# Layer 2's context arrives transposed from memory instead of being transposed on TensorE

## The edit

The host hands over a second input, the context transposed to (64, 256, 128). SyncE loads 128 KB of it per element into a `crT` ring of two, three slots before it is read. `transpose_context` (two TensorE transposes per element) and `context_copy` (one ScalarE copy per element) are gone, with the waits on their semaphores. The load of plain `c_in` stays, since layer 0 normalises it.

```diff
-        crT = ring(5, "crT", [P, KT, P])
+        crT = ring(2, "crT", [P, KT, P])
...
+            def load_context(n):
+
+                after(sp, v_done[2], n - 1)
+                sp.dma_start(crT[n % 2][:, :, :], a["ctx_T"][n].rearrange("(t p) q -> p t q", p=P)).then_inc(crT_loaded[n % 2], 16)
+
...
                 if single(3, slot) is not None:
                     load_gate(single(3, slot))
+                if single(8, slot) is not None:
+                    load_context(single(8, slot))
                 n = single(1, slot)
                 if n is not None and n + 2 < B:
-                    sp.wait_ge(tc_done, n + 1)
                     sp.wait_ge(in_h_ready, n + 1)
                     sp.wait_ge(xb0_ready, n + 1)
                     load_inputs(n + 2)
...
-            def context_copy(n):
-                act.wait_ge(tc_done, n + 1)
-                after(act, v_done[2], n - 4)
-                nc.scalar.copy(flat(crT[n % 5][:, :, :]), Y1[:, 0:D]).then_inc(tc_copied, 1)
-
...
-                if task_i(slot + 1) is not None:
-                    context_copy(task_i(slot + 1))
...
                 if l == 2:
-                    pe.wait_ge(tc_copied, n + 1)
+                    pe.wait_ge(crT_loaded[n % 2], 16 * (n // 2 + 1))
...
-            def transpose_context(slot, n):
-                pe.wait_ge(xc_loaded[n % 2], 32 * (n // 2 + 1))
-                after_task(pe, att_copied, last(task_d, slot - 1))
-                for t in range(KT):
-                    last_op = nc.tensor.transpose(Y1[:, t * P:(t + 1) * P], c_in[n % 2][:, t * P:(t + 1) * P], ident)
-                last_op.then_inc(tc_done, 1)
-
...
             def attend(slot, n, l):
                 pe.wait_ge(v_copied[l], n + 1)
                 after_task(pe, att_copied, last(task_d, slot - 1))
-                if last(task_i, slot + 1) is not None:
-                    pe.wait_ge(tc_copied, last(task_i, slot + 1) + 1)
...
-                if task_i(slot + 1) is not None:
-                    transpose_context(slot, task_i(slot + 1))
...
+    give("ctx_T", np.asarray(inputs["ctx_1024"]).transpose(0, 2, 1))
```

More of the change, by code:

```diff
@@ L214, in build @@
         t0_done = sem("t0_done")
-        tc_done = sem("tc_done")
         t0_copied = sem("t0_copied")
-        tc_copied = sem("tc_copied")
         o_gated = sem("o_gated")
@@ L227, in build @@
         xc_loaded = sems("xc_loaded", 2)
+        crT_loaded = sems("crT_loaded", 2)
         gate_loaded = sems("gate_loaded", 5)
@@ L519, in gelu @@
                 last_op.then_inc((gelu_a_done, gelu_done)[half], 1)
-            context_copy(0)
             for slot in range(SLOTS):
@@ L736, in project_kq @@
                 if l == 2:
-                    pe.wait_ge(tc_copied, n + 1)
+                    pe.wait_ge(crT_loaded[n % 2], 16 * (n // 2 + 1))
                 y0_free(slot)
-                for c0, w, tile in ((0, w_q[l], src), (D, w_k[l], (cT, src, crT[n % 5])[l])):
+                for c0, w, tile in ((0, w_q[l], src), (D, w_k[l], (cT, src, crT[n % 2])[l])):
                     for m in range(KT):
@@ L747, in project_v @@
                 y2_free(slot)
-                src = (cT, xT[(slot - 1) % 2], crT[n % 5])[l]
+                src = (cT, xT[(slot - 1) % 2], crT[n % 2])[l]
                 for t in range(KT):
@@ L834, in fc2 @@
                     last_op.then_inc(fc2_done, 1)
-            transpose_context(-1, 0)
             for slot in range(SLOTS):
```

## The program it belongs to

```python
def reference(x, ctx, cond, ...):                 # x, ctx: (64, 128, 256); cond: (64, 256)
    # layer 0: cross attention, query from x, keys and values from the NORMALISED context
    xq, xkv = ada_ln(x, cond), ada_ln(ctx, cond)
    x = x + attend(xq @ Wq + bq, xkv @ Wkv + bkv) @ Wp + bp          # 16 heads of 16
    # layer 1: self attention with shift, scale and gate from cond
    x = x + g_sa * (attend((ln(x) * (1 + sc_sa) + sh_sa) @ qkv_w + qkv_b) @ sa_proj_w + sa_proj_b)
    # layer 2: cross attention, keys and values from the RAW context
    x = x + attend(ln(x) @ q_w + q_b, ctx @ kv_w + kv_b) @ ca_proj_w + ca_proj_b
    # MLP
    h = gelu((ln(x) * (1 + sc_ff) + sh_ff) @ fc1_w + fc1_b)
    return x + g_ff * (h @ fc2_w + fc2_b)
```

## The kernel as it stood

| | |
|---|---|
| median of 3 timed runs | 2010.69 us (2005.64 to 2013.23) |
| profiled execution, its own time | 2005.15 us |
| its span in the trace | 2003.1 us |
| TensorE matmul busy | 1871.7 us (93%) |
| VectorE busy | 1472.3 us (73%) |
| ScalarE busy | 1291.0 us (64%) |
| GpSimd busy | 568.9 us (28%) |
| mean granted TensorE clock | 0.976 |
| data moved by DMA | 198.04 MB, mean 99 GB/s |
| chain that ended last | PE 87%, DMA 4%, issue 4%, DVE 3%, ACT 1%, SPq 1% |

### Its profile

How to read it: one execution, slowest core, us unless ns; L and a number is a source line. 1 busy time by engine, 2 the same in 40 slices (tenths; PEclk the granted TensorE clock), 3 DMA queues, 4 the chain that set the end, 5 groups by cost and what they waited for, 6 DMA issues and landing times.

```text
span 2003.1 us, 61464 instructions
## 1 busy us (share of the span) xinstructions
PE 1871.7 (93%) x23882; PEld 1601.0 (80%) x23882; DVE 1472.3 (73%) x2584; ACT 1291.0 (64%) x2751; POOL 568.9 (28%) x973
## 2 busy tenths in 40 slices
PE   4589999999999999999999999999999999999986
PEld 3468888888888888888888888888888888888865
DVE  1368777777777777777877877878787878777652
ACT  0246666676666666667666767766776667666643
POOL 0123322333223223333322323233333333332210
PEclk9789999999999999999999999999999999999988
DMA  6233333333333323333332333333333333332210
GB/s 205 78 94 107 98 92 109 97 97 105 98 92 104 99 91 105 106 98 100 107 99 91 106 113 99 94 104 109 101 97 105 107 99 102 105 99 90 82 46 25
DMA packets 190590, 198.04 MB, mean 99 GB/s; under 512 B 49888, under 2 KB 173984, under 8 KB 190176
## 3 DMA queue, kind: packets, MB, share of 16 engines
q1 hardware_dynamic: 178016, 168.92, 27.8%
q0 software_dynamic: 12288, 25.19, 3.4%
HBM read 61.10 MB, written 11.80 MB: 36 GB/s over the span
## 4 chain that ended last, share of the span: by engine, by line
PE 87%; DMA 4%; issue 4%; DVE 3%; ACT 1%; SPq 1%; POOL 0%; ACTq 0%; DVEq 0%; POOLq 0%
PE ps_y L742 19%; PE ps_y L822 12%; PE ps_y L832 11%; PE ps_x L769 10%; PE ps_y L806 9%; PE ps_y L757 7%; PE ps_y L750 7%; PE ps_x L727 6%; DMA qp<-q 3%; PE ps_y L793 2%; PE ps_y L779 1%; DVE nm L593 1%; PE ps_x L688 1%; PE ps_y L787 1%; DVE rsum L585 1%
## 5 line engine op out<-in xcount | busy, mean ns | idle before, releaser
L593 DVE TENSOR_REDUCE nm<-ps_x 128x16 f32<-128x2048 f32 x192 | 440.0, 2292 | 123.4 <-PE ps_x L727 122.5
L499 ACT ACTIVATE prob<-ps_x 128x1024 f32<-128x1024 f32 x384 | 372.5, 1022 | 205.2 <-PE ps_x L769 205.1
L585 DVE RECIPROCAL rsum<-o_sum 128x256 f32<-128x256 f32 x192 | 334.7, 1743 | 18.9 <-DMA o_sum<-att 18.9
L431 POOL DMA_DIRECT2D o_sum<-att x192 | 111.0, 578 | 731.4 <-ACT o_sum L509 708.7
L491 ACT ACTIVATE q<-ps_y,cols 128x128 f32<-128x128 f32 x384 | 120.0, 364 | 262.9 <-PE ps_y L742 262.9
L822 PE MATMUL ps_y<-mlpT,w_fc 128*128 128x128 f32 x2048 | 263.2, 283 | 0.9 <-ACT mlpT L452 0.9
L822 PEld LDWEIGHTS ps_y<-mlpT,w_fc 128*128 128x128 f32 x2048 | 245.8, 197 | 9.3 <-ACT mlpT L452 1.3
L769 PEld LDWEIGHTS ps_x<-qp,kp 17*128 17x128 f32 x6144 | 193.8, 190 | 74.2 <-issue 74.1
L832 PE MATMUL ps_y<-w_fc,hT 128*128 128x256 f32 x1024 | 248.0, 386 | 1.9 <-ACT hT L517 1.4
L769 PE MATMUL ps_x<-qp,kp 17*128 17x128 f32 x6144 | 230.8, 288 | 10.3 <-DMA qp<-max_scratch 6.1
L742 PE MATMUL ps_y<-xT,w_q 128*128 128x128 f32 x1536 | 228.3, 293 | 3.2 <-ACT cT L452 2.3
(11 more groups left out here) (78 smaller groups left out, 2810.4 us busy)
## 6 DMA issues: line engine op xcount, KB each, us to landing
gate<-gates_scratch SPq DMA_DIRECT2D x64, 512.0 KB, 3.9
qp<-q SPq DMA_DIRECT2D x192, 128.0 KB, 2.1
kp<-k SPq DMA_DIRECT2D x192, 128.0 KB, 2.2
o_sum<-att POOLq DMA_DIRECT2D x384, 64.0 KB, 2.2
qp<-q SPq DMA_DIRECT2D x192, 112.0 KB, 2.3
kp<-k SPq DMA_DIRECT2D x192, 112.0 KB, 2.3
x_in<-in_x SPq DMA_DIRECT2D x64, 128.0 KB, 2.2
c_in<-in_ctx SPq DMA_DIRECT2D x64, 128.0 KB, 2.3
```

The source lines that it names most:

```text
L499: nc.scalar.activation(prob[:, :, 2 * e:2 * e + 2, :], x_of[:, :, 2 * e:2 * e + 2, :], ACT.Exp, scale=SCALE).then_inc(done[l], 1)
L585: nc.vector.reciprocal(flat(rsum[:, :, :]), o_and_sum[:, 1, :]).then_inc(sum_inverted[l], 1)
L593: nc.vector.tensor_reduce(nm[slot % 2][:, 0:H].rearrange("p (c g) -> p g c", g=G), x_of, AX.X, ALU.max, negate=True).then_inc(max_done[l], 1)
```

## On the chip

New time over old: 0.9957, so close to no change.

The changed kernel took 2000.53 us against 2008.08 us (medians of 11 runs each); the ratio is 0.9957, 95% interval 0.9938 to 0.9975: 5 to 12 us faster, where 14 us had been summed up. In a second group of runs it took 2002.99 us against 2006.39 us (12 and 35 runs), ratio 0.9982 (0.9964 to 1.0001): at most 7 us faster, and perhaps not at all.

A forecast was written before the change was run, and what follows sets the result against it. TensorE was taken to bound the slot with the second MLP product; 64 times 0.22 us of transposes, 14 us, came off 2010.7 us, with copy and transfer at nothing, giving 1996.7 us (most likely 1997, range 1988 to 2005 us).

The forecast's parts named there:

- The class called most likely: Whole kernel: faster by over 0.5%, chance 0.72; within 0.5% had 0.21, slower by over 0.5% had 0.07.
- The main cause of the gain: Slot with the second MLP product: removing two context transposes saves 0.22 us, 64 times, 14 us, all on the path.
- The transfer: Added 128 KB load per element: lands in 2.3 us, about 2 us to spare before the next query padding.
- The rival: Next scores: late 512 B rows or held SyncE delay padding, 64 times 0.4 us, about 2022 us; slower class 0.07.
- The copy on ScalarE: During the MLP product: removing 0.37 us per element is worth nothing by itself, as ScalarE need only finish the exponentials.
- the sum itself: Whole run: 2010.7 - 14 = 1996.7 us, 0.7% faster; dropped waits cost nothing in the steady state.
- shifts with the start: Next slot: the padding wait, 3.55 us DMA and 1.13 us issue, counts from slot start and swallows no saved time.

## Looking back

### Why the prediction was nearly right, and which step missed

The forecast was 1997 us, 0.7% faster; measured were 2000.53 us and 0.43% (0.25 to 0.62), which is inside its range of 1988 to 2005 us. The class called most likely, faster by over 0.5%, was just missed in that group, whose interval includes it, and missed again in a second group at 0.18% (0 to 0.36).

**The main cause of the gain** is the one forecast: two transposes, 0.22 us, stood in an unbroken run of TensorE work, in the slot with the second MLP product. That slot took 10.515 us before and 10.294 us after in the mean of 56 elements (of 64, without the fill and drain of the pipeline), 14 us over 64. Put back into the changed kernel, they bring the slot to 10.516 us and cost 11 to 17 us (2014.25 us, against 1997.7 to 2003.0 us for the kernels without them timed beside it).

**The transfer costs nothing that these runs can tell**, as argued. It is issued 3.6 us ahead of the padding (the transfers that spread out queries and keys) and lands in 2.2 us. Without it the kernel took 0.9959 of the time before, with it issued three times 0.9959, with it once 0.9957 and 0.9982. The rival, a padding held up by 512-byte rows at 2022 us, did not happen.

**The copy on ScalarE was worth no more than the noise**, as argued: with the copy there and only the transposes gone the kernel took 1980.67 us, 0.985 of the kernel before (0.982 to 0.987); with the copy gone too, the transfer in and the same number of TensorE instructions per element, 1973.1 us, 0.983 (0.981 to 0.986).

**The step that missed is the sum itself**: it took the 14 us of the steady slots over to the whole run and put everything else at nothing. Measured were 8.6 us by the ratio (5 to 12) and 3.6 us (0 to 7) in the two groups, and every kernel without the transposes and with 765 TensorE instructions per element stayed under 14 us (ratios of 0.9939 to 0.9982). The parts differ between two traces of the same changed kernel. Against the one trace before, the first lost 5.3 us while the pipeline filled, won 15.1 us over the 56 elements behind that and lost 4.2 us in the drain; the second lost 1.4 us, won 11.2 us and won 1.1 us. Its span was 10.9 us below that before, while the median of its group was 3.4 us below: one trace of each does not stand for the medians. The granted clock of the first 200 us was 0.85 in both traces, against 0.87 before, so the clock alone does not give the 5.3 us. In the second group the mean clock over whole runs was 0.9738 before (35 runs) and 0.9717 after (12 runs), about 8 us more at 1.2 GHz; at most half of that can be lost time. What takes the rest stays open.

**A step that held here but is not safe** is that the wait for padded queries and keys, once per element in the slot behind, "shifts with the start" and otherwise stays as it is. It did stay: that slot took 8.17 us in the mean before, 8.12 and 8.19 us in the two traces after. But its length is not a constant of the work. TensorE's program is loaded during the run in packets of 16 KB, 256 instructions each, which took 1.1 us apiece in the trace before (median). Where one starts 3.3 to 6.5 us into that slot (a hit), the slot takes 8.5 us, elsewhere 7.9 us; the 3.55 us of transfer that the prediction read come from a slot with a hit. With 773 instructions per element before and 765 after, the packets creep through the element and hit 24 of 56 before, 22 and 24 after. That the two are alike is luck, which the forecast did not weigh: an edit that removes instructions changes a second thing beside the work.

The size of that second thing was shown with the change in place and no work altered. With three idle waits per element added, which makes 768 instructions per element and no hits, the kernel took 1973.1 us, ratio 0.9832 (0.9806 to 0.9857). With 80 idle instructions more at the start, which moves each fetch 80 instructions earlier and hits all 56, it took 2044.48 us, ratio 1.019 (1.0165 to 1.0214). Both lie outside the range of the forecast. Of the 73.5 us between their traces, 5.4 us are the 80 instructions themselves, 59 us stand in the 56 elements, 39 of them in the slots that were hit and 20 in slots behind them at a lower clock, and the rest lies in fill and drain. So the place of the fetches moved the time by some four times what the transposes are worth.

The Trainium skill, "Runtime: NRT & Kernel Launch", section "Instruction fetch mechanics", states that the instruction buffer is refilled in 16 KiB blocks of 256 instructions over a DMA queue of the sequencer's own, and that crossing a block costs one tail-bump, "mostly hidden". The block size agrees with the traces here (192 packets, 3.15 MB, for 49,111 instructions). "Hidden" does not hold where TensorE waits for transfers: the slot with that wait took 0.6 to 0.7 us longer per hit.

**The kernel with the transposes put back** came out 8 us slower than the kernel before, though it has the same TensorE work and less on ScalarE. It has 30 hits against 24, but its 56 waiting slots are together only 1 us longer in the traces; the rest of the difference stands in fill and drain, 4.2 and 3.9 us, and its cause is open.

How the fetch delays the padding was not measured by itself. What the traces show is that they go together: SyncE took over 0.9 us for one of the padding's four issues in 218 of 224 slots with a hit and in none of 336 without, and fewer data packets moved in that stretch (344 against 607). That fetch and padding meet on the same DMA engines is inferred from this.

### What to carry to other kernels

A transpose in an unbroken chain of TensorE work was worth its time in the chain, and a load issued early into a queue that was idle then cost nothing that could be measured: both could be read from the trace before. But where a kernel waits on small transfers once per period, look at the instruction queue's packets against that wait and at the number of TensorE instructions per period: at 768, three times 256, their place was fixed, and a few idle waits chose a good or a bad one. A change of under 2% that also changes the instruction count is not explained until the place of the fetches is the same on both sides. And a loss seen at the ends of one trace is not a cause yet: a second trace of the same kernel did not have it.

### What the runs showed of the hardware that was not expected

- 80 instructions without work at the start of TensorE's program, with 768 per element, made the same kernel 3.6% slower (2044.48 against 1973.1 us). 5.4 of the 71 us passed before the first scores.
- A fetch is one packet of 16 KB on the instruction queue, 1.0 to 1.3 us in the median of each of ten traces. Where it starts 3.3 to 6.5 us into the slot that waits for the padding, that slot is 0.6 us longer (8.54 against 7.92 us, 224 and 336 slots of ten traces).
- Longer waits can cost twice: in the slot behind a wait of TensorE the granted clock sometimes fell to 1.2 GHz for part of the slot, which made it mostly 1.6 us longer. This struck 11 slots of 56 in the kernel where every fetch hit, none in the fastest kernel, where none did, and 1 to 6 in the eight other traces.
